# A gated delta-rule layer over 8 cores: keys before queries and values, and the gates' bias as a one-row product on TensorE

## The chip, the cores and the metric

The kernel runs on all 8 cores of one Trainium2 chip. Each core has TensorE (PE: matmuls, with PEld for its weight loads), VectorE (DVE), ScalarE (ACT), GpSimd (POOL) and SyncE (SP), which here issues the DMAs. The engines run their own instruction streams and meet at semaphores. The time is that of the slowest core, in microseconds of device time.

## The reference

Four sequences of 512 tokens with 256 features go through two layers; the change touches only the mixer of the first, a gated delta rule with 16 heads of 128. Cut to that:

```python
q = l2norm(silu(conv4(x @ Wq))) * DK ** -0.5
k = l2norm(silu(conv4(x @ Wk)))
v = silu(conv4(x @ Wv))
g = -exp(A_log) * softplus(x @ Wf1 @ Wf2 + dt_bias)   # one decay for 16 key rows
beta = sigmoid(x @ Wb)
for t in tokens:                                      # S is 128 x 128 per head
    S = S * exp(g[t])[:, None]
    S = S + k[t][:, None] * (beta[t] * (v[t] - k[t] @ S))[None, :]
    o[t] = q[t] @ S
y = rmsnorm(o * silu(x @ Wg + bg)) * norm_w           # per head
out = x + y @ Wo
```

After it come a routed expert layer, an ALiBi attention, a latent attention and a second expert layer, which both kernels compute alike.

## The kernel before, in words

Two cores share a sequence and compute the first layer twice. `delta_block` walks over four groups of four heads (`GROUPS`, `SLOTS`), with all 512 tokens of each head in four chunks of 128 (`TPB`), so a group has 16 cells (head, chunk). All engines run the same list of groups, each in an order written out by hand; `p_units` to `z_units` list, for every PSUM bank, its uses in order and the semaphore count that frees it. An engine waits only for what its next instruction needs, and what stands behind it on its list waits too.

A group consists of these stages:

- **Projections.** `project(n, g)` multiplies a head's 128 columns of V, K or Q (n from 0 to 11: values, then keys, then queries) with the tokens. ScalarE's `tap` copies the bank with the last weight of the convolution, VectorE's `conv` adds three more shifted products, ScalarE's `silu` ends it. Those of the next group run inside the current one: values in the elimination, keys and queries in the chunk chain, the last one in the next front.
- **The front.** `norm(m)` turns keys and queries, and ScalarE squares and sums them (`squares`); GpSimd's `norms` makes the factors `brk` and `cc` from the keys' sums, and `rq` from the queries'. `gates(b, c)` projects the gates of chunk b, VectorE's `add_gates` adds the bias from a tile that holds it on all 128 partitions, and ScalarE's `silu_gates` works in place in SBUF. For each of the levels 0 to 4, which pair blocks of 1, 2, 4, 8 and 16 tokens, decay factors are loaded from DRAM into `dec` (two buffers, 1 MB per level), GpSimd multiplies the keys (`scale`) and VectorE the upper halves of the queries (`scale_q`) into `KQ[level % 2]`, TensorE multiplies pairs of 32 tokens (`level`), and VectorE's `take_pairs` masks, turns and scales them. `turn_values` turns the values, and VectorE's `take_values` scales them by `brk`.
- **The elimination.** Five steps of products on TensorE (`eliminate`), subtractions on VectorE and spreading on ScalarE invert the 32-token triangles; levels 5 and 6 (`near_pairs`, `far_pairs`) are filled in. Then the joins to 64 and 128 tokens (`join_a` to `far_b`) and the turning of the decayed keys (`turn_keys`).
- **The chunk chain.** For c = 0 to 3 the state is read, corrected and updated, the output gated (`y_gated`), its mean square taken, scaled by GpSimd (`scale_y`), turned and multiplied with `Wo`. GpSimd's level 0 and 1 products for the next group stand behind `scale_y` of chunks 2 and 3.

SyncE issues the loads in order: a level's `dec` goes out when the products of two levels before have been taken from its buffer by GpSimd and by VectorE (`scaled`, `q_scaled`).

## Time and profile before

| | |
|---|---|
| median of 3 runs | 1060.34 us (1059.61 the fastest) |
| the profiled execution | 1057.47 us |
| its span on the slowest core (core 4) | 1055.7 us |
| spans of the eight cores | 1043.0 to 1055.7 us |
| busy: TensorE, its weight loads | 901.1 us (85%), 637.8 us (60%) |
| busy: VectorE, ScalarE, GpSimd | 569.6 us (54%), 439.8 us (42%), 370.7 us (35%) |
| fronts of groups 1, 2, 3 (from the first key norm to the elimination) | 197.4 to 236.1, 327.0 to 367.7, 453.3 to 492.2 us |

A busy share is a mean over stages with different limits. A row of the timeline gives start, duration, engine, line, operation, what is written from what, shapes, how many instructions were merged, and in brackets how long the engine had been idle and what it waited for; `issue` is idle time in which it waited for nothing that the profile shows. TensorE runs a product in f32 as two instructions, so a product of two 128-row parts shows as x4. The clock column gives the granted TensorE clock, 1.0 being the upper of its two levels, 2.4 GHz. The kernel's first 575 us or so are the first layer's mixer.

### The profile page before, as it was taken

The page shows a single profiled execution, that of the slowest core. Times are in us where ns is not written, and L with a number is a line of the kernel's source. Part 1 is how long each engine was busy: PE and PEld are TensorE (multiplying, and loading weights), DVE is VectorE, ACT ScalarE, POOL GpSimd, SP SyncE. Part 2 cuts the span into 40 slices and gives each one's busy share as a digit, 9 for nine tenths or more (in the row PEclk, how much of TensorE's full clock was granted, in tenths as well). Part 3 has the DMA queues.
Part 4 walks back from the last instruction along what each step waited for, and adds up shares of the span by engine and source line. Part 5 has one row for each costly group of instructions (what it writes and reads, how often), then busy time and mean ns, then how long its engine had stood idle before and what let it go on. Part 6 is the DMA issues. An engine that isn't in the chain of part 4 may idle for free. (4 is left out here: it accounts for less than half of the span.)

```text
span 1055.7 us, 23239 instructions; the slowest of 8 cores (1043.0 to 1055.7 us)
## 1 busy us (share of the span) xinstructions
PE 901.1 (85%) x9388; PEld 637.8 (60%) x9402; DVE 569.6 (54%) x1282; ACT 439.8 (42%) x1190; POOL 370.7 (35%) x321
## 2 busy tenths in 40 slices
PE   5664889969898598987977899959998999988998
PEld 3233766648765476656866555635555666666665
DVE  1858656687475874877623323359874333345333
ACT  2552554536445364553722311028872433333111
POOL 3558451796317873388712000076400000000000
PEclk9896978989699798998879899989999999999999
DMA  5447730176303653037100414024900050001331
GB/s 126 115 110 171 168 76 7 49 180 164 82 1 71 170 153 82 1 83 180 43 1 6 145 51 123 24 79 122 277 4 1 1 165 2 1 1 43 107 106 53
DMA packets 58010, 88.26 MB, mean 84 GB/s; under 512 B 8272, under 2 KB 27056, under 8 KB 57904
## 3 DMA queue, kind: packets, MB, share of 16 engines
q1 hardware_dynamic: 57632, 86.51, 31.4%
q8 instruction: 75, 1.23, 0.5%
q14 instruction: 31, 0.25, 0.1%
q10 hardware_dynamic: 272, 0.26, 0.1%
HBM read 82.56 MB, written 4.19 MB: 82 GB/s over the span
## 5 line engine op out<-in xcount | busy, mean ns | idle before, releaser
L677 POOL TENSOR_TENSOR KQ<-KT,dec 128x512 f32<-128x512 f32 x128 | 180.8, 1443 | 24.5 <-DMA dec<-decay 18.9
L939 PE MATMUL bankP<-XT,W 128*128 128x512 f32 x192 | 100.7, 652 | 19.9 <-DVE VT L1304 7.7
L825 ACT ACTIVATE Qd<-Rc 32x256 f32<-32x256 f32 x160 | 66.0, 412 | 62.2 <-DVE Rc L1448 60.4
L939 PE MATMUL bankQ<-KQ 128*32 128x32 f32 (+2 forms) x2944 | 55.3, 211 | 31.6 <-issue 24.3
L1807 PE MATMUL e_bank_d<-e_dn,e_hT 128*128 128x256 f32 (+1 forms) x288 | 77.1, 399 | 0.0
L939 PEld LDWEIGHTS bankQ<-KQ 128*32 128x32 f32 (+1 forms) x2944 | 49.3, 120 | 44.9 <-issue 34.0
L939 PEld LDWEIGHTS bankP<-XT,W 128*128 128x128 f32 x192 | 35.7, 206 | 59.7 <-issue 34.2
L1858 DVE TENSOR_TENSOR e_hT<-e_sg,e_bank_u 128x512 f32<-128x512 f32 (+2 forms) x54 | 27.1, 506 | 81.6 <-PE e_bank_u L1793 66.6
L718 POOL TENSOR_TENSOR yrs<-yms,mhalf 128x4 f32<-128x4 f32 x16 | 16.2, 1011 | 152.7 <-DVE yms L1325 152.7
L1846 ACT ACTIVATE e_sg<-e_bank_g 128x512 f32<-128x512 f32 (+1 forms) x36 | 17.7, 491 | 122.9 <-PE e_bank_g L1793 122.9
L1807 PEld LDWEIGHTS e_bank_d<-e_dn,e_hT 128*128 128x128 f32 (+1 forms) x288 | 50.1, 189 | 26.0 <-issue 21.5
L1374 DVE TENSOR_TENSOR KQ<-QT,dec 128x1024 f32<-128x1024 f32 x28 | 40.8, 1461 | 37.3 <-DMA dec<-decay 36.8
L2196 ACT ACTIVATE c_s<-c_s,c_nmax 128x512 f32<-128x512 f32 x64 | 45.9, 717 | 22.4 <-DVE c_nmax L2274 22.4
L2274 DVE CUSTOM_DVE_ANT_0 c_s<-c_bank_s,c_table 128x512 f32<-128x512 f32 x64 | 43.6, 686 | 7.7 <-remote 5.0
L2048 POOL TENSOR_SCALAR c_table<-c_dist,c_slopes 128x896 f32<-128x896 f32 x16 | 41.1, 2581 | 15.2 <-DVE c_nmax L2274 15.2
L2116 PE MATMUL c_bank_t<-ident,c_s 128*128 128x128 f32 x256 | 42.5, 290 | 2.4 <-ACT c_pT L2180 2.4
L2031 POOL MEMSET c_Vb<- 128x2048 f32 x1 | 1.8, 1806 | 121.3 <-POOLq L108 121.3
L1304 DVE SCALAR_TENSOR_TENSOR QT<-bankP,cw,QT 128x511 f32<-128x511 f32 (+2 forms) x48 | 35.8, 748 | 11.4 <-ACT QT L761 10.2
L2583 DVE COPY l_pT<-l_bank_t 128x512 f32<-128x512 f32 (+1 forms) x32 | 17.8, 558 | 40.6 <-PE l_bank_t L2458 40.6
L1304 DVE SCALAR_TENSOR_TENSOR KT<-bankP,cw,KT 128x511 f32<-128x511 f32 (+2 forms) x48 | 35.5, 747 | 4.6 <-ACT KT L761 3.5
L1304 DVE SCALAR_TENSOR_TENSOR VT<-bankP,cw,VT 128x511 f32<-128x511 f32 (+2 forms) x48 | 35.8, 745 | 3.4 <-ACT VT L761 2.3
L2116 PEld LDWEIGHTS c_bank_t<-ident,c_s 128*128 128x128 f32 x256 | 28.0, 143 | 15.2 <-issue 11.1
(318 smaller groups left out, 2095.4 us busy)
## 6 DMA issues: line engine op xcount, KB each, us to landing
dec<-decay SPq DMA_DIRECT2D x144, 256.0 KB
e_gu<-in_L_ffn_gate_up SPq DMA_DIRECT2D x18, 368.0 KB, 3.1
e_gu<-in_L_ffn_gate_up SPq DMA_DIRECT2D x9, 512.0 KB, 3.8
e_dn<-in_L_ffn_down SPq DMA_DIRECT2D x36, 128.0 KB, 3.5
l_W<-in_L_ffn_kv_wT SPq DMA_DIRECT2D x8, 512.0 KB, 9.6
decay<-KQ SPq DMA_DIRECT2D x9, 256.0 KB, 6.2
W<-in_L_attn_Wv SPq DMA_DIRECT2D x4, 512.0 KB, 7.5
W<-in_L_attn_Wk SPq DMA_DIRECT2D x4, 512.0 KB, 7.9
```

The source lines that it names most:

```text
L677: last = nc.gpsimd.tensor_tensor(out[:, v], a[:, v], b[:, v], ALU.mult)
L825: last = nc.scalar.activation(Qd[near(j), eight(h), near(j)], Rc[near(j), eight(h), :], ACT.Copy)
L939: return nc.tensor.matmul(out, lhsT, rhs, start=first, stop=last)
L1304: nc.vector.scalar_tensor_tensor(v, PU.tile(x)[:, 0:T - j], cw[:, k, SLOTS * g + b, TAPS - 1 - j:TAPS - j], v, ALU.mult, ALU.add).then_inc ...
L1374: nc.vector.tensor_tensor(up(KQ[k % 2][:, 1, :], s), up(QT[:, :], s), up(dec[:, k % 2, :], s), ALU.mult).then_inc(q_scaled, 1)
L1807: last = nc.tensor.matmul(bank_d[n % 2][:, i, :], hT[e % 2][0:q, f, t * P:(t + 1) * P], dn[j][0:q, f, :], start=(f == 0), stop=(f == FC - 1))
L1858: nc.vector.tensor_tensor(hT[e % 2][0:q, f, :], sg[f][0:q, :], bank_u[f][0:q, 0:tokens], ALU.mult).then_inc(h_ready, 1)
L2048: nc.gpsimd.tensor_scalar(table[:, h % TABLES, :], aw.dist[:, :], aw.slopes[:, h:h + 1], None, ALU.mult).then_inc(table_ready, 1)
L2116: last = nc.tensor.transpose(bank_t[u % 2][:, j * P:(j + 1) * P], s[u % R][:, j * P:(j + 1) * P], ident[:, :])
L2196: nc.scalar.activation(s[u % R][:, :], s[u % R][:, :], ACT.Exp, scale=-1.0, bias=nmax[:, u % R:u % R + 1], accum_out=sums[:, g, it, a:a + ...
L2274: nc.vector.tensor_tensor_reduce(out=s[u % R][:, :], in0=bank_s[u % SB][:, :], in1=table[:, h % TABLES, off:off + T], scale=1.0, scalar=3. ...
L2583: nc.vector.tensor_copy(pT[i][:, :], bank_t[i][:, 0:WIDTH[i]]).then_inc(t_taken, 1)
```

## The change

**Order of the projections.** Keys come first, then queries, then values. Their weights are loaded in that order, each with a semaphore of its own (`k_loaded`, `q_loaded`, `v_loaded`). Keys of the next group are projected one step earlier: `project(0)` ahead of the elimination, 1 to 3 behind its steps 0 to 2. There are two key tiles (`KTs`) and two of `cc`.

**What moves with them.** GpSimd's level 1 product of the next group goes ahead of this group's first `scale_y`, the level 0 product ahead of the last, and the key norms behind the first. TensorE's four key norms go into the joins and chunk 0, with ScalarE's squares. VectorE's `scale_q(0)` goes into chunk 3. TensorE's `level(0)` opens the next front. The last keys (`KP`) are written behind the far pairs, into `KQ[0]`. In group 0 the last two value heads (`EARLY` = 10) are projected inside the front. `Ysb` and `BY` now lie on parts of `LL` that are no longer used.

**The gates.** The product of each chunk gets a third part: a row of ones (1x128) times one row of the bias (1x512), added in the bank. `add_gates` is gone; ScalarE's `silu_gates` reads the bank and writes `gate`. The load of the bias is the same as before.

**The values.** `take_values` goes from VectorE (four instructions of 512 columns) to ScalarE (16 of 128 columns, each with its own scale).

The core of the diff:

```diff
@@ load_first
         eng.dma_start(self.cw[:, :, :, :], self.w["L0_attn_conv"]).then_inc(self.const_loaded, 16)
+        self.load_k(eng, 0)
+        self.load_q(eng, 0)
         self.load_v(eng, 0)
-        self.load_kq(eng, 0)
@@ z_units
-            order = []
+            order = [norm_of(0, m) for m in range(SLOTS)]
             for g in range(GROUPS):
-                order += [(("norm", g, 1), (squared, 2 * SLOTS * g + 2))]
                 if g:
                     order += [turn(g - 1, TPB - 1)]
...
                 order += [product(g, l, 1, 1) for l in range(SMALL)]
+                if g < GROUPS - 1:
+                    order += [norm_of(g + 1, m) for m in range(SLOTS)]
@@ sync
                 sp.wait_ge(*PU.full(("proj", grp, PRE - 1)))
                 if more:
-                    gw.load_v(sp, grp + 1)
+                    gw.load_k(sp, grp + 1)
                 for k in range(SMALL - 1, LEVELS):
                     load_decay(k)
                 if more:
-                    gw.load_kq(sp, grp + 1)
+                    gw.load_q(sp, grp + 1)
+                    gw.load_v(sp, grp + 1)
@@ gpsimd
                     if k >= 2:
                         pool.wait_ge(*QU.full(("pairs", grp, k - 2)))
                     elif grp and k:
-                        pool.wait_ge(*DU.full(("o", grp - 1, TPB - 1)))
+                        pool.wait_ge(*QU.full(("near", grp - 1, 1)))
                     elif grp:
-                        pool.wait_ge(*QU.full(("far", grp - 1, SLOTS - 1)))
+                        pool.wait_ge(*YU.full(("y", grp - 1, TPB - 1)))
...
                 pool.wait_ge(norm_ready, 2 * (grp + 1))
+                if more:
+                    pool.wait_ge(silu_done, PRE * (grp + 1) + SLOTS)
+                    scale(1, grp + 1)
                 for c in range(TPB):
+                    if more and c == TPB - 1:
+                        scale(0, grp + 1)
                     scale_y(c, grp)
-                    if more and c >= TPB - 2:
-                        pool.wait_ge(silu_done, PRE * (grp + 1) + 2 * SLOTS)
-                        scale(c - (TPB - 2), grp + 1)
+                    if more and c == 0:
+                        pool.wait_ge(bv_ready, SLOTS * (grp + 1))
+                        norms(0, grp + 1)
@@ scalar
+                    for i in range(4):
+                        t = 4 * b + i
+                        last = nc.scalar.activation(bv[:, t, :], PU.tile(x)[:, i * P:(i + 1) * P], ACT.Copy,
+                                                    scale=brk[:, t:t + 1])
...
-                    act.wait_ge(gate_added, TPB * grp + b + 1)
-                    v = chunk_of(gate[:, :, :], b)
-                    nc.scalar.activation(v, v, ACT.Silu).then_inc(gate_done, 1)
+                    nc.scalar.activation(chunk_of(gate[:, :, :], b), cells(units.tile(x)[:, :], DH), ACT.Silu
+                                         ).then_inc(gate_done, 1)
@@ tensor
-                    last = mm(units.tile(x)[:, :], XT[:, c, b * P:(b + 1) * P], W[:, 3, c, :], c == 0, c == KC - 1)
+                    mm(units.tile(x)[:, :], XT[:, c, b * P:(b + 1) * P], W[:, 3, c, :], c == 0, False)
                     if c == KC - 1:
-                        last.then_inc(units.written, 1)
+                        mm(units.tile(x)[:, :], ones[:, :], bg[0:1, :], False, True).then_inc(units.written, 1)
...
                 if more:
-                    pe.wait_ge(v_loaded, 16 * (grp + 2))
+                    pe.wait_ge(k_loaded, 16 * (grp + 2))
+                    project(0, grp + 1)
                 for l in range(SMALL):
                     eliminate(l, 0)
                     eliminate(l, 1)
-                    if more and l < SLOTS:
-                        project(l, grp + 1)
+                    if more and l < SLOTS - 1:
+                        project(l + 1, grp + 1)
@@ vector
                             conv(SLOTS + 2 * c - 1, grp + 1)
+                            if c == TPB - 1:
+                                scale_q(0, grp + 1)
```

TensorE at the start of group 1's front, from the last `Wo` product of the chunk chain. `bankQ<-KQ 32x32 x64` is a level, `bankD<-W,XT` a chunk's gates, L1011 the norms. Before:

```order
L939 MATMUL bankP0<-wo,yT1 128x256 x4
L958 MATMUL bankZ<-ident,y1_0 128x128 x4
L939 MATMUL bankP1<-XT,W 128x512 x2
L1011 MATMUL bankT<-ident,KT 128x128 x4
L1011 MATMUL bankZ<-ident,KT 128x128 x4
```

With the change (L1074 are the norms, `bankD<-bg,ones` the bias):

```order
L1009 MATMUL bankP0<-wo,yT1 128x256 x4
L1028 MATMUL bankZ<-ident,y1_0 128x128 x4
L1009 MATMUL bankQ1<-KQ0 32x32 x64
L1009 MATMUL bankP1<-XT,W 128x512 x2
L1074 MATMUL bankT<-ident,QT 128x128 x4
L1009 MATMUL bankD<-W,XT 128x512 x2
L1009 MATMUL bankD<-bg,ones 128x512
L1009 MATMUL bankQ0<-KQ1 32x32 x64
```

Level 0 now opens the front and level 1 follows the first gates; the two key norms are not there any more, and each pair of gate products has a third behind it.

GpSimd from chunk 2's `scale_y` in group 0 to the next group's norms (L718 to L723 are one `scale_y`; `KQ0<-KT,dec` is level 0's product, `KQ1<-KT,dec` level 1's). Before:

```order
L718 TENSOR_TENSOR yrs<-yms,mhalf 128x4
L720 TENSOR_TENSOR yscale<-yrs,rq 128x4
L723 TENSOR_TENSOR y1_0<-y1_0,yscale 128x512
L677 TENSOR_TENSOR KQ0<-KT,dec 128x512 x4
L718 TENSOR_TENSOR yrs<-yms,mhalf 128x4
L720 TENSOR_TENSOR yscale<-yrs,rq 128x4
L723 TENSOR_TENSOR y1_1<-y1_1,yscale 128x512
L677 TENSOR_TENSOR KQ1<-KT,dec 128x512 x4
L703 TENSOR_SCALAR ss<-sq 128x16
L704 TENSOR_TENSOR rr<-ss,mhalf 128x16
```

With the change, the same place (L748 to L753 are one `scale_y`):

```order
L748 TENSOR_TENSOR yrs<-yms,mhalf 128x4
L750 TENSOR_TENSOR yscale<-yrs,rq 128x4
L753 TENSOR_TENSOR y1_0<-y1_0,yscale 128x512
L700 TENSOR_TENSOR KQ0<-KT1,dec 128x512 x4
L748 TENSOR_TENSOR yrs<-yms,mhalf 128x4
L750 TENSOR_TENSOR yscale<-yrs,rq 128x4
L753 TENSOR_TENSOR y1_1<-y1_1,yscale 128x512
L700 TENSOR_TENSOR KQ0<-KT1,dec 128x512 x4
L700 TENSOR_TENSOR KQ1<-KT1,dec 128x512 x4
```

Level 0's product keeps its place; behind the last `scale_y` stands level 2's product at once, then level 3's, where level 1's and the key norms stood.

## Rows read from the trace of the kernel before

**Rows 1.** The page: the span, and the queue of instructions with packets and MB.

```profile
span 1055.7 us, 23239 instructions; the slowest of 8 cores (1043.0 to 1055.7 us)
...
q8 instruction: 75, 1.23, 0.5%
```

**Rows 2.** Stretches of group 2: busy time of each engine, clock, DMA.

```profile
core 4: us, PE busy (x) PEld busy (x) DVE busy (x) ACT busy (x) POOL busy (x), PEclk, DMA share, GB/s
327.00:367.70 40.70, 26.53 (x725) 19.12 (x723) 29.77 (x43) 17.52 (x83) 34.78 (x27) 0.88 0.59 145
367.70:377.20 9.50, 9.46 (x101) 8.19 (x101) 4.89 (x11) 3.55 (x9) 8.64 (x6) 0.78 1.00 247
414.00:453.30 39.30, 37.33 (x196) 27.10 (x196) 25.72 (x54) 17.98 (x50) 11.69 (x13) 0.93 0.05 12
```

**Rows 3.** Timeline of GpSimd around the front of group 2: start, duration, operation.

```profile
320.86 4.96 POOL L677 TENSOR_TENSOR KQ<-KT,dec 128x512 f32<-128x512 f32 x4
...
330.34 5.95 POOL L677 TENSOR_TENSOR KQ<-KT,dec 128x512 f32<-128x512 f32 x4
336.94 0.56 POOL L703 TENSOR_SCALAR ss<-sq 128x16 f32<-128x16 f32 x1 [0.65 <-ACT bankZ L814]
...
342.71 11.89 POOL L677 TENSOR_TENSOR KQ<-KT,dec 128x512 f32<-128x512 f32 x8 [1.60 <-DMA dec<-decay]
```

**Rows 4.** Timeline of the DMA queue and VectorE in the same front.

```profile
334.00 6.07 SPq L587 DMA_DIRECT2D dec<-decay  x8
...
331.69 2.23 DVE L1374 TENSOR_TENSOR KQ<-QT,dec 128x1024 f32<-128x1024 f32 x1 [0.15 <-issue]
...
342.66 1.23 DVE L1374 TENSOR_TENSOR KQ<-QT,dec 128x1024 f32<-128x1024 f32 x1 [4.87 <-DMA dec<-decay]
```

**Rows 5.** Timeline of TensorE in the same front and the elimination's first step.

```profile
335.00 0.60 PE L1011 MATMUL bankZ<-ident,KT 128*128 128x128 f32 x4
335.44 1.89 PE L939 MATMUL bankP<-wo,yT 128*128 128x256 f32 x8
...
346.66 0.65 PE L939 MATMUL bankQ<-KQ 128*32 128x32 f32 x32 [4.67 <-issue]
...
367.74 2.05 PE L939 MATMUL bankY<-LL,Qd 128*128 128x128 f32 x8 [2.69 <-DVE LL L1416]
...
373.35 1.88 PE L939 MATMUL bankP<-XT,W 128*128 128x512 f32 x4
...
377.17 1.16 PE L939 MATMUL bankY<-LL,Qd 128*128 128x128 f32 x8
```

**Rows 6.** TensorE's waits in groups 2 and 3: total, times, longest.

```profile
PE bankQ L939 <- issue: 10.2, 4, 4.7
...
PE bankQ L939 <- issue: 5.3, 2, 3.2
```

**Rows 7.** Timeline of GpSimd in group 1's chunk chain.

```profile
297.85 1.02 POOL L718 TENSOR_TENSOR yrs<-yms,mhalf 128x4 f32<-128x4 f32 x1 [23.66 <-DVE yms L1325]
```

**Rows 8.** Timeline: level 0's products and first elimination products of groups 0, 1, 3.

```profile
104.52 2.05 PE L939 MATMUL bankY<-LL,Qd 128*128 128x128 f32 x8 [3.93 <-DVE LL L1416]
...
191.31 4.96 POOL L677 TENSOR_TENSOR KQ<-KT,dec 128x512 f32<-128x512 f32 x4
...
236.10 2.05 PE L939 MATMUL bankY<-LL,Qd 128*128 128x128 f32 x8 [3.65 <-DVE LL L1416]
...
447.20 4.96 POOL L677 TENSOR_TENSOR KQ<-KT,dec 128x512 f32<-128x512 f32 x4
...
492.18 2.05 PE L939 MATMUL bankY<-LL,Qd 128*128 128x128 f32 x8 [3.79 <-issue]
```

**Rows 9.** Timeline of TensorE in group 1's chunk 0: a projection.

```profile
289.06 3.62 PE L939 MATMUL bankP<-XT,W 128*128 128x512 f32 x4
```

**Rows 10.** Timeline of ScalarE: a copy from PSUM with a scale.

```profile
244.55 0.69 ACT L761 ACTIVATE VT<-bankP,cw 128x512 f32<-128x512 f32 x1 [2.15 <-PE bankP L939]
```

**Rows 11.** The first weight load (KB, us to landing), and TensorE's first projection.

```profile
W<-in_L_attn_Wv SPq DMA_DIRECT2D x1, 512.0 KB, 5.5
...
20.90 3.34 PE L939 MATMUL bankP<-XT,W 128*128 128x512 f32 x4 [3.63 <-issue]
```

More of the change, by code:

```diff
@@ L373, in delta_block @@
         brk = sb("brk", [P, CELLS])
-        cc = sb("cc", [P, CELLS])
+        ones = sb("ones", [1, P])
+        ccs = [sb(f"cc{j}", [P, CELLS]) for j in range(2)]
         rq = sb("rq", [P, CELLS])
@@ L897, in body @@
                 take_keys(3)
+                if more:
+                    squares(0, grp + 1)
                 for h in range(2):
@@ L901, in body @@
                                          ACT.Copy, scale=-1.0).then_inc(r_whole, 1)
+                if more:
+                    squares(1, grp + 1)
                 for c in range(TPB):
@@ L1179, in body @@
                     y_turn(grp - 1, TPB - 1)
+                else:
+                    project(EARLY, grp)
                 gates(1, 0)
                 gates(1, 1)
[L1182 removed]
+                norm(SLOTS + 1, grp)
                 if grp:
                     y_out(grp - 1, TPB - 1)
[L1185 to L1189 removed]
+                level(2)
+                if not grp:
+                    project(EARLY + 1, grp)
+                norm(SLOTS + 2, grp)
                 for b in range(2, TPB):
@@ L1219, in body @@
                 turn_keys(3)
+                if more:
+                    norm(0, grp + 1)
                 far_a(0)
@@ L1222, in body @@
                 far_b(0)
+                if more:
+                    norm(1, grp + 1)
                 far_b(1)
@@ L1265, in body @@
                         last.then_inc(Q_written, 1)
+                    if more and c == 0:
+                        norm(3, grp + 1)
                     pe.wait_ge(*DU.free(("o", grp, c)))
@@ new lines, in scale_q @@
+            def scale_q(k, grp):
+                dve.wait_ge(dec_loaded[k % 2], loads_of(grp, k))
+                dve.wait_ge(silu_done, PRE * grp + 2 * SLOTS)
+                if k >= 2:
+                    dve.wait_ge(*QU.full(("pairs", grp, k - 2)))
+                elif grp and k:
+                    dve.wait_ge(*DU.full(("o", grp - 1, TPB - 1)))
+                elif grp:
+                    dve.wait_ge(*QU.full(("far", grp - 1, SLOTS - 1)))
+                s = 1 << k
+                nc.vector.tensor_tensor(up(KQ[k % 2][:, 1, :], s), up(QT[:, :], s), up(dec[:, k % 2, :], s),
+                                        ALU.mult).then_inc(q_scaled, 1)
```

322 lines of the change are left out of this document (172 added, 150 removed).

## The prediction

> **What bounds the kernel now.** I read the page first, then the stretches, then the clock times of single engines in one group of heads. The page gives 1055.7 us from first to last instruction on the slowest core [rows 1], in an execution of 1057.47 us, so 1.8 us lie around the span. The chain on the page covers only the experts at the end; the change touches the first layer, `delta_block`, alone, so its stretches must be read by themselves.
>
> The stretches show three kinds of work per group [rows 2]. In the front (327.0 to 367.7 us, the third of four groups) TensorE works 26.5 of 40.7 us and GpSimd 34.8. In the elimination behind it TensorE works all the time, in the chunk chain (414.0 to 453.3) 37.3 of 39.3. The front is the place with room, and it is a GpSimd and DMA stage.
>
> GpSimd's own times say why [rows 3]. It writes the decayed keys of level 0 at 320.86, then runs `scale_y`, then level 1 at 330.34 (5.95 us), then from 336.94 the key norms, and only at 342.71 levels 2 and 3, for which it waited on a load. Level 2's load was issued at 334.00 [rows 4]: it needs VectorE's product of the queries for level 0, which ran from 331.69 for 2.23 us, because the queries are projected last. The load was in 8.7 us after its issue. From 342.71 on there is little slack: levels 2 and 3 take 11.89 us, level 4 follows, then TensorE's level 4 and VectorE's `take_pairs(4)`, and the elimination starts at 367.74 [rows 5], 25.0 us later.
>
> One more thing stands there. TensorE stops in the middle of levels, where the program waits for nothing: in this front four times, 10.2 us in all and 4.7 at most, in group 3 twice for 5.3 [rows 5, 6]. A level is a dense run of small products, many instructions in little time. Queue 8, of kind instruction, moved 75 packets and 1.23 MB [rows 1], 16 KB each, through the DMA engines that the `dec` loads keep full. I read these stops as instructions that arrive late. Today most of that time lies under GpSimd's work.
>
> **The change, part by part.** *Keys first.* Keys are projected during the elimination, so their product for level 1 can run before the chunk chain, where GpSimd idles 23.66 us [rows 7], and their norms between two `scale_y`. Both are covered; without the cover they cost 5.95 and some 4.2 us. Level 0 stays: its product must wait until the last chunk has read the buffer, and it stands behind the `scale_y` of chunk 2, so it starts at 320.86 as before. It takes 4.96 us alone; beside a VectorE product of the same kind it takes 5.95 [rows 3, 4], so it ends at 326.8. The query product for level 0 now runs inside the last chunk. Level 2's load goes out at 326.3 at the earliest and is in 8.7 us later, at 335.0 instead of 342.7. **GpSimd's chain starts 7.7 us earlier**; followed as before it puts the elimination at 360.0.
>
> *TensorE's list in the front* is filled from the other side. Between 327.0 and 367.7 it works 26.5 us [rows 2]. Add two projections: `project(11)`, which began before 327.0, and `project(0)` of the next group, 1.8 us each (373.35, 1.88 us [rows 5]). Take off four key norms, 0.44 each, from 335.00 to the next row at 335.44 [rows 5]. Add the bias: four one-row products of 512 columns. No row has one contraction row; a projection is two products of 512 columns, so 0.9 each from above, and the small products of a level (32 instructions in 0.65 us [rows 5]) make it a few hundredths from below. In columns, of which it has 512, it is nearest to the projection: 0.86 each, 3.4 us. Sum: 26.5 + 1.8 + 1.8 - 1.8 + 3.4 = 31.7 us. From level 0's start at 326.8 that gives 358.5 without one stop. The Trainium skill (TensorE: Matmul & The Clock Gate, "Why this matters for your kernels") says that a single product with 32 contraction rows takes as long as one with 128; by it the bias costs the full 0.9 each, 3.6 us.
>
> *Stops.* Level 1 now comes 5 us after level 0 and level 2 some 9 us after that, so instructions have time to arrive; levels 3 and 4 close up. I allow 2.5 us of the 5.3 to 10.2 seen: elimination at 358.5 + 2.5 = **361.0** instead of 367.74, **6.7 us** in group 2. That is 40.1 us from the start of level 0's product, against 44.8 in group 1 (191.31 to 236.10 [rows 8]): 4.7 there. In group 3 nothing is projected, 38.3 against 45.0 (447.20 to 492.18 [rows 8]): 6.7. The Trainium skill (Runtime: NRT & Kernel Launch, "Instruction fetch mechanics") calls the price of crossing a 16 KB block of instructions mostly hidden; the trace's 4.7 us disagree. By that rule the front would end at GpSimd's bound, 360.0.
>
> *The first step of the elimination.* Behind the idle time (2.69 us) a bank of its products takes 2.05 us against 1.16 in the next step, and the granted clock of the stretch is 0.78 against 0.93 in the chunk chain [rows 2, 5]: part of it ran at the lower of the two levels. If the front is dense the clock stays up; step 0 to step 1, 9.4 us now (367.74 to 377.17), takes four banks, a projection and the near pairs at full speed, 3.7 + 1.8 + 2.0 = 7.5. Gains 1.9, and about 2.9 in groups 1 and 3.
>
> *The rest of a group.* `project(3)` leaves step 3: up to 1.8 us, but VectorE's convolution of 2.3 us sits there too; I take 0.7. Four key norms enter the tail. Two stand between the first product of chunk 0 and its state update, where the clock is low (a projection takes 3.62 us [rows 9]), 0.95 us together; one costs 0.5 ahead of the far joins, one lies in a wait: -1.5. The squares, `take_values` and the SiLU from PSUM fall to ScalarE, in its waits: a copy of 512 columns from PSUM with a scale takes 0.69 us [rows 10]. VectorE loses eight instructions of about 0.65 us in the front, where it was not last: nothing.
>
> *Group 0.* Today the elimination starts at 104.52 [rows 8]. With keys first GpSimd is free for it at 51.8, but level 1 overwrites tiles that must be stored first, near 58.8. Then 5.95, key norms 5, level 2 at 69.8 to 75.8, TensorE's level 2, `project(11)` until 79; only then the queue issues the key weights and level 4's load, 8 us. Level 4's product 87 to 93, elimination at 98.9 by the 5.85 us seen in group 2. Another 1.5 us less, since the first weights to be loaded were in after 5.5 us, at 14.4, while TensorE waited for all three until 20.9 [rows 11]. Gain 7.1, plus 2.1 in step 0: 9.2.
>
> **Sum.** 9.2 + (4.7 + 2.9) + (6.7 + 1.9) + (6.7 + 2.9) = 35.0; three times 0.7 - 1.5 takes 2.4. 32.6 us off 1057.47 leaves 1024.9 for an execution like the profiled one. The median of the runs shown is 2.9 us above it: forecast 1028.
>
> **Rivals.** *No stops.* The front ends at GpSimd's 360.0, 1 us less per group, and the rest of `project(3)` comes through: 6 us, 1022. For it: levels 0, 1 and 2 move apart. Against: every front of the trace has stops.
>
> *Instructions become the bound*, as nothing hides the stops any more. At 8 us per front the elimination stands at 366.5: group 1 loses 0.9, groups 2 and 3 gain 1.2 each, half of the clock's gain stays (3.8), group 0 keeps 9.2, the tails take 2.4: 12 us, 1048. For it: 10.2 us in group 2, with more idle time than the new front has.
>
> *Slower than before.* The same place one step on: each of five levels waits 4.7 us, 23 us per front; the elimination stands at 381.9. It decides from about 11 us per front, where 32.6 us and the clock's share are eaten; at 23 us groups 1 to 3 lose 16, 14 and 14, against 9.2 - 2.4: 1098. No front showed more than 10.2.
>
> *Shared port.* GpSimd's moved products could slow VectorE in the tail, as its 1.23 us product took 2.23 beside one [rows 4]. 1 us per tail is 3 us, 1031. The Trainium skill (GPSIMD Engine Reference, "1. Specifications") limits this to VectorE instructions with two SBUF inputs or in a two-port mode; by that rule only `scale_q` counts, whose price is in the sum.
>
> **How the numbers follow.** Forecast 0.46, shared port 0.06, no stops 0.18, instructions as the bound 0.25, slower 0.05. The range reaches from below the third to the middle of the fourth, 1014 to 1048; the bias at 0 instead of 3.4 us per front lies in it. A measurement of this kernel tells about 2% from no change, here 1039. The first three lie below it and a fifth of the fourth: faster 0.74. Slower by over 2% needs 18 us of stops per front: 0.03. Same 0.23.
>
> **What would show it.** GpSimd's level-2 product right behind `scale_y(3)`, 14 us after level 0's start (now 21.9); 40 us from there to the elimination; TensorE over 31 of some 34 us busy in the front; the first bank of the elimination near 1.1 us; bias instructions like those of a projection. It is wrong if the stops of a front add to over 5 us, if the clock is low there, or if `take_values` on ScalarE holds `project(0)` back.

## The result, and the profile after the change

| | before | with the change |
|---|---|---|
| median, first comparison | 1062.28 us | 1072.54 us |
| ratio, 95% interval | | 1.010 [1.007, 1.013] |
| median, second comparison, later | 1068.11 us | 1068.80 us |
| ratio, 95% interval | | 1.003 [0.998, 1.008] |
| the profiled execution, its span | 1057.47, 1055.7 us | 1063.91, 1061.4 us |

No change by the measure of 2%, and nowhere near the 1028 us that were forecast. Ratios are taken from fast executions alone, while the medians given here are over all, with the slow ones in which some cores show a lower granted clock. The page of the changed kernel:

```profile
span 1061.4 us, 23386 instructions; the slowest of 8 cores (1045.5 to 1061.4 us)
...
PE 917.7 (86%) x9434; PEld 630.6 (59%) x9434; DVE 556.0 (52%) x1250; ACT 459.3 (43%) x1254; POOL 369.0 (35%) x322
...
q8 instruction: 75, 1.23, 0.5%
...
L700 POOL TENSOR_TENSOR KQ<-KT,dec 128x512 f32<-128x512 f32 x128 | 182.4, 1457 | 93.2 <-DMA dec<-decay 75.5
L1009 PE MATMUL bankP<-XT,W 128*128 128x512 f32 x192 | 110.6, 706 | 41.0 <-DVE KT L1394 30.1
```

The last line is the one to stop at. The projections (`bankP<-XT,W`) now idle 41.0 us ahead of themselves, 30.1 of them for VectorE's convolution of the keys. In the kernel before it was 19.9 us:

```profile
L939 PE MATMUL bankP<-XT,W 128*128 128x512 f32 x192 | 100.7, 652 | 19.9 <-DVE VT L1304 7.7
```

To see where time went, I took six marks of each group from each core's timeline and formed the mean over the eight cores: E, the first product of elimination step 0; the first of step 1; J, the first near join; C, chunk 0's first product; y and Y, the state products of chunks 1 and 3. In us:

| | before | changed | conv_early | proj_back | g0_queue | before_conv_late | early_k_again | level1_late |
|---|---|---|---|---|---|---|---|---|
| start of E, group 0 | 102.5 | 100.6 | 101.6 | 98.0 | 93.1 | 101.9 | 95.7 | 96.9 |
| Y to E (end of chain and front), groups 1 to 3 | 51.5 | 44.5 | 45.2 | 43.8 | 43.9 | 51.6 | 45.2 | 44.9 |
| step 0, groups 0 to 2 | 9.5 | 7.4 | 7.5 | 8.2 | 8.0 | 9.6 | 7.4 | 7.6 |
| step 1 to J, groups 0 to 2 | 23.4 | 33.8 | 23.4 | 23.8 | 24.0 | 33.6 | 22.6 | 22.4 |
| J to y, groups 0 to 2 | 22.8 | 20.3 | 23.3 | 24.3 | 24.3 | 27.0 | 22.1 | 22.3 |
| y to Y, groups 0 to 2 | 20.6 | 22.9 | 21.3 | 21.1 | 21.1 | 20.6 | 21.9 | 20.8 |
| end of the first layer | 569.3 | 568.7 | 546.1 | 543.2 | 537.8 | 612.1 | 534.9 | 534.9 |

(The other columns are the experiments below.) The changed kernel wins 7.0 us in each of three fronts, 2.1 in step 0 and 2.5 from J to y; it loses 10.4 behind step 1 and 2.3 from y to Y, and its first layer ends where it did before. Each column is one profiled execution. A second one of the changed kernel (`after_again`, below) ended its first layer 7 us later with the same code, so smaller differences in the last row show nothing by themselves.

The stretches of group 2 on core 5, which answer to [rows 2]; columns: stretch, busy of TensorE, its loads, VectorE, ScalarE, GpSimd, clock, DMA share, GB/s. First the front, then step 0, then steps 1 to 4.

```profile
329.40:364.70 35.30, 32.80 (x724) 19.70 (x725) 24.86 (x34) 18.09 (x69) 25.95 (x19) 0.90 0.68 184
364.70:372.20 7.50, 7.50 (x102) 6.14 (x100) 4.71 (x11) 4.27 (x10) 6.23 (x5) 1.00 0.95 260
372.20:405.40 33.20, 24.17 (x490) 18.63 (x489) 17.61 (x45) 17.22 (x44) 18.01 (x18) 0.85 0.21 59
```

TensorE works 32.8 of 35.3 us in the front (26.5 of 40.7 before), step 0 runs at full clock, and then it works only 24.2 of 33.2 us, in the stage that it had filled. GpSimd and TensorE in that front, answering to [rows 3, 5]:

```profile
323.44 5.95 POOL L700 TENSOR_TENSOR KQ<-KT,dec 128x512 f32<-128x512 f32 x4
...
337.76 11.87 POOL L700 TENSOR_TENSOR KQ<-KT,dec 128x512 f32<-128x512 f32 x8 [4.51 <-DMA dec<-decay]
350.46 11.84 POOL L700 TENSOR_TENSOR KQ<-KT,dec 128x512 f32<-128x512 f32 x8 [0.83 <-DMA dec<-decay]
```

```profile
334.39 1.88 PE L1009 MATMUL bankD<-W,XT 128*128 128x512 f32 x4
336.20 1.12 PE L1009 MATMUL bankD<-bg,ones 1*128 1x512 f32 x2
337.25 1.30 PE L1009 MATMUL bankQ<-KQ 128*32 128x32 f32 x128
...
358.70 1.00 PE L1009 MATMUL bankQ<-KQ 128*32 128x32 f32 x94 [1.73 <-issue]
...
364.75 1.05 PE L1009 MATMUL bankY<-LL,Qd 128*128 128x128 f32 x8
...
372.15 1.16 PE L1009 MATMUL bankY<-LL,Qd 128*128 128x128 f32 x8
...
374.93 1.06 PE L1009 MATMUL bankZ<-LL,Qd 128*128 128x128 f32 x8
379.98 2.88 PE L1009 MATMUL bankP<-XT,W 128*128 128x512 f32 x4 [3.99 <-DVE KT L1394]
...
392.08 3.78 PE L1009 MATMUL bankP<-XT,W 128*128 128x512 f32 x4 [3.72 <-DVE KT L1394]
```

Level 2's product comes 14.3 us behind level 0's, the elimination 41.3 us behind it, one stop of 1.73 us is left. But when step 1 is done at 376, TensorE stands 4 us ahead of `project(2)`, runs it and the diagonal at the lower clock (2.88 us against 1.88), and does the same again ahead of `project(3)`. VectorE in the same place, core 5 too:

```profile
377.15 0.54 DVE L1511 TENSOR_TENSOR LL<-LL,bankZ 128x384 f32<-128x384 f32 x1
377.62 2.30 DVE L1394 SCALAR_TENSOR_TENSOR KT<-bankP,cw,KT 128x511 f32<-128x511 f32 x3
384.70 0.76 DVE L1468 COPY_PREDICATED Aqc<-near_eye,bankQ 128x512 f32<-128x512 int32 x1 [4.78 <-PE bankQ L1009]
```

This gives the theory. `bankP` has two buffers, used in turn (a ring of two), and the bank for `project(l)` is free when `conv(l-2)` is done. The change moved `project(l+1)` behind step l, but VectorE still does `conv(l-1)` behind its products of step l. So TensorE's in-order queue waits through VectorE's products and a 2.3 us convolution, and step l+1 stands behind the projection. Before, `project(l)` behind step l needed `conv(l-2)`, which had been done one step earlier. The rival is that the stretch grew for another reason: more work, the bias, late instructions or the clock.

### The profile page after: what moved, and what is told of

Read it like the earlier page. It is cut to its first block and busy times, and to the rows that moved or that the text cites. A ratio compares the mean times of both kernels' runs of the same rounds, so it can differ in the third digit from the quotient of the medians.

```text
span 1061.4 us, 23386 instructions; the slowest of 8 cores (1045.5 to 1061.4 us)
## 1 busy us (share of the span) xinstructions
PE 917.7 (86%) x9434; PEld 630.6 (59%) x9434; DVE 556.0 (52%) x1250; ACT 459.3 (43%) x1254; POOL 369.0 (35%) x322
## 5 line engine op out<-in xcount | busy, mean ns | idle before, releaser
L1009 PE MATMUL bankP<-XT,W 128*128 128x512 f32 x192 | 110.6, 706 | 41.0 <-DVE KT L1394 30.1
L1009 PEld LDWEIGHTS bankP<-XT,W 128*128 128x128 f32 x192 | 38.4, 221 | 80.1 <-issue 34.8
L1454 DVE TENSOR_TENSOR KQ<-QT,dec 128x1024 f32<-128x1024 f32 x28 | 47.2, 1688 | 30.6 <-DMA dec<-decay 27.1
L2271 ACT ACTIVATE c_s<-c_s,c_nmax 128x512 f32<-128x512 f32 x64 | 46.0, 719 | 22.9 <-DVE c_nmax L2349 22.9
L2349 DVE CUSTOM_DVE_ANT_0 c_s<-c_bank_s,c_table 128x512 f32<-128x512 f32 x64 | 43.6, 686 | 7.1 <-PE c_bank_s L2183 5.7
L748 POOL TENSOR_TENSOR yrs<-yms,mhalf 128x4 f32<-128x4 f32 x16 | 16.2, 1011 | 76.2 <-DVE yms L1415 76.0
L2658 DVE COPY l_pT<-l_bank_t 128x512 f32<-128x512 f32 (+1 forms) x32 | 17.8, 558 | 41.3 <-PE l_bank_t L2533 41.3
```

The source lines that it names most:

```text
L1009: return nc.tensor.matmul(out, lhsT, rhs, start=first, stop=last)
L1454: nc.vector.tensor_tensor(up(KQ[k % 2][:, 1, :], s), up(QT[:, :], s), up(dec[:, k % 2, :], s), ALU.mult).then_inc(q_scaled, 1)
L2271: nc.scalar.activation(s[u % R][:, :], s[u % R][:, :], ACT.Exp, scale=-1.0, bias=nmax[:, u % R:u % R + 1], accum_out=sums[:, g, it, a:a + ...
L2349: nc.vector.tensor_tensor_reduce(out=s[u % R][:, :], in0=bank_s[u % SB][:, :], in1=table[:, h % TABLES, off:off + T], scale=1.0, scalar=3. ...
```

## Experiments

**1. `conv_early`: mend the hand-over.** The changed kernel with

```diff
-                    if more and l:
-                        conv(l - 1, grp + 1)
+                    if more and l < SLOTS:
+                        conv(l, grp + 1)
```

> The changed kernel with one edit: in the elimination VectorE does the convolution of head l right behind its products of step l, no longer behind those of step l+1. Theory A (bank hand-over): the changed kernel loses its gain because project(l+1) now stands behind elimination step l on TensorE and needs the bank that conv(l-1) frees, which VectorE does one step too late; the 30.1 us of PE bankP <- DVE KT waits in the first layer fall below 8 us, the stretch from elimination step 1 to the near joins shrinks from 34 us to 24 or 25 us in groups 0 to 2, and the time falls by 24 to 30 us below the changed kernel, to about 1043 us. Theory B (the stretch is longer because TensorE has more work there, or because its instructions arrive late or its clock is low): the waits get another name, the stretch stays over 31 us and the time stays within 6 us of the changed kernel.

Median 1049.45 us (1043 were expected), ratio to before 0.986 [0.981, 0.991]. TensorE's waits in the first layer on core 5 (total, times, longest), first the changed kernel, then this one:

```profile
PE bankP L1009 <- DVE KT L1394: 30.1, 8, 6.4
```

```profile
PE bankP L1009 <- DVE QT L1394: 8.0, 7, 2.4
PE bankP L1009 <- DVE KT L1394: 7.6, 2, 6.4
```

The stretch from step 1 to the joins is 23.4 us again and the first layer ends 22.6 us earlier. The theory stands; the rival falls. The projection and the diagonal behind the wait run at the upper clock again (1.88 and 1.30 us; in the changed kernel the projection took 2.88):

```profile
354.48 1.06 PE L1009 MATMUL bankZ<-LL,Qd 128*128 128x128 f32 x8
355.37 1.88 PE L1009 MATMUL bankP<-XT,W 128*128 128x512 f32 x4
357.19 1.30 PE L1009 MATMUL bankQ<-QT,KT 128*32 128x32 f32 x128
```

**2. `before_conv_late`: make the same fault in the kernel before.**

```diff
-                    if more and l:
-                        conv(l - 1, grp + 1)
+                    if more and l > 1:
+                        conv(l - 2, grp + 1)
...
+                if more:
+                    conv(SLOTS - 1, grp + 1)
                 turn_inverse()
```

> The kernel before with one edit: VectorE does the convolution of head l one elimination step later (behind its products of step l+2, the fourth one after the last step). So project(l) needs a bank that VectorE frees only behind its products of the same step: the relation that the changed kernel has, without any other part of the change. Theory A (bank hand-over) expects the stretch from elimination step 1 to the near joins to grow from about 23 to 32 us or more in groups 0 to 2, TensorE's waits on bankP <- DVE KT or VT to rise by about 25 us, and the time to rise by 20 to 30 us, near 1080. If only something else in the change lengthens that stretch, the time stays within 6 us of the kernel before.

Median 1104.13 us, ratio 1.035 [1.004, 1.067].

```profile
PE bankP L939 <- DVE VT L1304: 30.5, 8, 6.4
```

In the kernel before, the same line:

```profile
PE bankP L939 <- DVE VT L1304: 7.6, 2, 6.4
```

Without any other part of the change the stretch grows from 23.4 to 33.6 us, with the same 30 us of wait. The 6.4 us at the very start are in both. The first layer grew by 42.8 us, more than the 20 to 30 expected: the last convolution now stands ahead of `turn_inverse`, and J to y is 4.2 us longer, a cost of this edit alone.

**3. `proj_back`: take the early projections back.** The changed kernel with

```diff
-                    project(0, grp + 1)
                 for l in range(SMALL):
...
-                    if more and l < SLOTS - 1:
-                        project(l + 1, grp + 1)
+                    if more and l < SLOTS:
+                        project(l, grp + 1)
```

and ScalarE's taps one step later again.

> The changed kernel with its key projections back at their old places: no project(0) ahead of the elimination, project(l) behind step l, ScalarE's tap of it one step later; keys are still first. Theory A: project(l) again needs only conv(l-2), so the stretch from elimination step 1 to the near joins goes back to about 24.5 us (project(2) and project(3) included), the front keeps its gain less the 1.8 us of project(0) (1.8 us shorter still), and the time falls by 22 to 28 us below the changed kernel, to about 1045 us. Theory B (the other edits of the change lengthen the stretch): the stretch stays over 31 us and the time moves by less than 6 us.

Median 1048.65 us, ratio 0.987 [0.978, 0.995]; the first layer ends 25.5 us earlier than in the changed kernel. The stretch is 23.8 us, and the front keeps its gain (43.8 us against 44.5; 1.8 less was expected, 0.7 came). Against `conv_early`, where the early projections stay and don't wait, the layer ends 2.9 us earlier. No gain from projecting early shows, then. A likely reason, not tested apart: what they save behind the elimination `project(0)` takes in the dense front.

**4, 5, 6. The bias.** `bias_dve` is the changed kernel with the bias on VectorE again, `bias_only` the kernel before with the one-row products and the SiLU from PSUM alone, `keys_only` is `proj_back` with the bias on VectorE. The core of it, in `gates`:

```diff
-                    mm(units.tile(x)[:, :], XT[:, c, b * P:(b + 1) * P], W[:, 3, c, :], c == 0, False)
+                    last = mm(units.tile(x)[:, :], XT[:, c, b * P:(b + 1) * P], W[:, 3, c, :], c == 0, c == KC - 1)
                     if c == KC - 1:
-                        mm(units.tile(x)[:, :], ones[:, :], bg[0:1, :], False, True).then_inc(units.written, 1)
+                        last.then_inc(units.written, 1)
```

> The changed kernel with the bias of the gates again added by VectorE and the SiLU in place, no one-row products. If the price of the bias on TensorE is what its durations say, 4 products of about 1.05 us per group on the path of the front, the time falls by up to 4 x 4.2 = 17 us; if the front is then held by GpSimd's products or by VectorE's four additions of 0.65 us each, it falls by 4 to 8 us. Theory A expects the larger part to be hidden in the front: 4 to 8 us faster than the changed kernel, with the stretch from elimination step 1 to the near joins unchanged at 34 us. Theory B (the bias is what eats the gain): 15 us or more.

> The kernel before with only the bias and SiLU part of the change: the one-row products on TensorE, ScalarE's SiLU from PSUM, VectorE's four additions gone; the order values, keys, queries stays. There TensorE has room in the front (26.5 of 40.7 us busy), so theory A expects it within 4 us of the kernel before, on either side. If the bias is what eats the gain (theory B), it is 10 to 17 us slower than the kernel before.

> Keys first without the rest: the changed kernel with its key projections at the old places (as proj_back) and the bias again added by VectorE (as bias_dve). If the one-row products cost what they cost in the kernel before (4.2 us per front), it is 10 us or more faster than proj_back, near 1038. If GpSimd and its loads hold the new front, as they did when the bias alone was taken back in the changed kernel, it is the same as proj_back within 3 us or slower by 2 to 5 us because VectorE's four additions stand among its products.

Ratios to before: `bias_dve` 1.013 [1.009, 1.018], `bias_only` 1.012 [1.006, 1.019], `keys_only` 0.984 [0.965, 1.004]. `bias_dve` missed my expectation of 4 to 8 us: it is no faster than the changed kernel, its fronts (Y to E) are 47.7, 47.9 and 43.5 us against 44.8, 45.4 and 43.4. `bias_only` missed it as well and came out as B had it there, 1.2% slower, some 13 us: its three fronts are 55.4, 54.9 and 55.3 us against 51.0, 52.0 and 51.6, on average 3.7 longer, near the 4.2 us that four products cost. (Its first layer ends 6.3 us later in the profiled execution; the rest of the 13 us isn't accounted for.) GpSimd in `bias_only` waits for TensorE's pairs:

```profile
352.31 11.93 POOL L679 TENSOR_TENSOR KQ<-KT,dec 128x512 f32<-128x512 f32 x8 [4.17 <-PE bankQ L947]
```

In the order of before TensorE is thus on the path of the front, in spite of 14 us without work in it. Its stops count in that: between level 0 and the elimination they were 8.4, 7.7 and 7.0 us here, against 5.7, 8.1 and 5.5. The edit also moves ScalarE's SiLUs ahead of some squares, but TensorE waits for no bank of the gates in that front on core 5.

In the new order the products cost nothing in the fronts of groups 1 to 3: the fronts of `keys_only` (43.9, 44.0, 44.0) and `proj_back` (43.7, 44.1, 43.7) are equal. In group 0 they even seem to help: the elimination starts at 104.7 us in `bias_dve` (100.6 in the changed kernel) and at 102.3 in `keys_only` (98.0 in `proj_back`), where TensorE's stops are also longer (4.6 and 5.2 us against 0.8 and 1.3). `keys_only` ends its first layer 8.9 us behind `proj_back`. Why was not looked into. Why `bias_dve` gets longer in groups 1 and 2 was not settled either; on core 5 in group 2 level 2 starts 15.2 us behind level 0, not 14.3, and `project(0)` takes 3.75 us, not 2.83.

**7. `g0_queue`: group 0.** The changed kernel gains 1.9 us up to the first elimination, where 7.1 were forecast. GpSimd, then the DMA queue in group 0 of the changed kernel:

```profile
73.23 5.74 POOL L700 TENSOR_TENSOR KQ<-KT,dec 128x512 f32<-128x512 f32 x4 [1.41 <-PE bankQ L1009]
91.38 11.88 POOL L700 TENSOR_TENSOR KQ<-KT,dec 128x512 f32<-128x512 f32 x8 [12.41 <-DMA dec<-decay]
```

```profile
81.52 0.39 SPq L272 DMA_DIRECT2D W<-in_L_attn_Wk  x1
82.01 18.12 SPq L607 DMA_DIRECT2D dec<-decay  x11
```

The queue waits for `project(11)` ahead of the key weights, and level 4's load stands behind them. `proj_back` with this in the queue's list:

```diff
+                if not grp:
+                    load_decay(SMALL - 1)
                 sp.wait_ge(*PU.full(("proj", grp, PRE - 1)))
                 if more:
                     gw.load_k(sp, grp + 1)
-                for k in range(SMALL - 1, LEVELS):
+                for k in range(SMALL - 1 if grp else SMALL, LEVELS):
                     load_decay(k)
```

> The changed kernel with its key projections at the old places (as the run proj_back) and one more edit in group 0: the queue issues level 4's load ahead of the key weights, whose load stands behind project(11). In proj_back the elimination of group 0 starts at 98.0 us, mean of the cores. If level 4's load in front of which the weights stand sets that start, it moves to 91 to 94 us and the time falls by 4 to 6 us against proj_back, to about 1043; if TensorE's list (project(10), project(11), the values) is what ends last there, it stays at 96 to 98 us and the time within 2 us.

Median 1038.02 us, ratio 0.973 [0.957, 0.989]. The elimination of group 0 starts at 93.1 us, 4.9 earlier than in `proj_back`: the load set that start.

**8. `small_loads`: what TensorE's stops are.** In `load_rows` of the kernel before:

```diff
-                    sp.dma_start(dec[:, k % 2, b * T:(b + 1) * T], src).then_inc(dec_loaded[k % 2], 16)
+                    n = P if grp else T
+                    sp.dma_start(dec[:, k % 2, b * T:b * T + n], src[:, :, 0:n]).then_inc(dec_loaded[k % 2], 16)
```

> The kernel before with the loads of the decay rows cut to a quarter of their bytes in groups 1 to 3 (the first 128 of 512 columns of each head; the rest of the tile keeps older values, so this part of the computation is left out). It tests the reading that TensorE's stops in the middle of a level are instructions that arrive late because the decay loads fill the DMA engines. If so, the stops of the fronts of groups 1 to 3 (4 to 10 us each) shrink to less than 2 us each, and GpSimd's waits for dec go as well: the fronts get 5 to 9 us shorter and the time falls by 15 to 25 us. If the stops have another cause (the instructions' own packets, or TensorE's sequencer), they stay at 4 us or more per front while the waits for dec go, and the time falls by less than 12 us.

This leaves out the decay of the other columns in groups 1 to 3. Median 1053.66 us, ratio 0.986 [0.954, 1.017], inconclusive as a time; the first layer ends 8.0 us earlier. The stops (`bankQ <- issue`, between level 0 and the elimination, mean over the cores) in groups 0 to 3 are 4.3, 2.8, 3.8, 2.6 us against 4.3, 5.7, 8.1, 5.5 before. Where the loads are cut they halve; in group 0, where they are not cut, they stay. That is between the two cases that were expected (under 2 us, or 4 and more). So the loads have a part in them, but a part is left that this doesn't explain, and that the stops are instructions which arrive late is not shown.

**9 to 13. GpSimd beside VectorE, and repeats.** Two things were left: J to y is shorter in the changed kernel than in the mended ones, and y to Y longer. VectorE and GpSimd behind the elimination of group 1 in `conv_early`:

```profile
255.41 1.70 DVE L1541 COPY R<-Rc 32x512 f32<-32x512 f32 x4
257.14 4.71 DVE L1549 COPY Aqk<-Aqc 32x512 f32<-32x512 f32 x4
```

```profile
257.30 5.67 POOL L700 TENSOR_TENSOR KQ<-KT,dec 128x512 f32<-128x512 f32 x4
```

Four copies of the same size take 1.70 us without a GpSimd product beside them and 4.71 beside GpSimd's last key product. In the changed kernel the late elimination had put the copies behind that product, so it did not meet them. There its level 1 product met chunk 1 instead. GpSimd, then VectorE, in group 1 of the changed kernel:

```profile
293.90 4.95 POOL L700 TENSOR_TENSOR KQ<-KT,dec 128x512 f32<-128x512 f32 x4 [15.81 <-PE bankQ L1009]
```

```profile
295.71 1.13 DVE L1611 SCALAR_TENSOR_TENSOR U<-bankY,cc,bv 128x128 f32<-128x128 f32 x4 [0.20 <-PE bankY L1009]
297.29 0.36 DVE L1413 TENSOR_TENSOR yms<-ysum,rq 128x4 f32<-128x4 f32 x1 [0.44 <-ACT ysq_junk L997]
297.68 1.20 DVE L1415 TENSOR_SCALAR yms<-yms 128x4 f32<-128x4 f32 x1
```

An instruction on 128x4 elements takes 1.20 us instead of 0.17. The four ahead of it, which read `bankY` in PSUM, take 1.13 us, as they do in `conv_early`:

```profile
277.71 1.13 DVE L1611 SCALAR_TENSOR_TENSOR U<-bankY,cc,bv 128x128 f32<-128x128 f32 x4 [0.20 <-PE bankY L1009]
```

There GpSimd's level 1 product had run from 271.50 to 276.44, ahead of them.

`k_last_wait` is `g0_queue` with one line ahead of GpSimd's last product, `early_k_wait` the same on `conv_early` with group 0's order:

```diff
                 pool.wait_ge(*QU.full(("far", grp, SLOTS - 1)))
+                pool.wait_ge(aqk_spread, grp + 1)
```

> The kernel of the run g0_queue with one wait more: GpSimd starts its last product of the decayed keys in a group only when VectorE has made its copies into R and Aqk behind the elimination. In g0_queue 16 copies into R take 13.7 us on the slowest core, 859 ns each, where they took 414 ns each in the changed kernel; they run beside that GpSimd product. Theory A (the two engines hinder each other on these copies): R and Aqk copies take 410 to 430 ns each, the stretch from the near joins to chunk 0's first product shrinks by 1 to 2 us in groups 0 to 2, and the time falls by 2 to 5 us against g0_queue. Rival (the copies are long for another reason, or GpSimd's later product then delays the next load and level 1's product into chunk 1): the copies stay long, or VectorE's small additions in chunk 1 take over 1 us each and the time is the same or up to 4 us longer.

> The kernel of the run conv_early (early projections kept, VectorE's convolution one step earlier) with group 0's load order of g0_queue and the wait of k_last_wait. Theory A: copies into R and Aqk fall from 664 and 907 ns to 410 to 430 ns each, so the stretch from the near joins to chunk 1's state product shrinks from 24.7, 22.9 and 22.2 us to 20 to 21 us in groups 0 to 2; with 5 us from group 0's start the first layer ends 10 to 13 us earlier than in conv_early (546.1 us), the time is near 1037. Rival: only group 0's start moves, 5 us.

The copies, in `g0_queue` and then in `k_last_wait` (busy, mean ns of one):

```profile
L1540 DVE COPY R<-Rc 32x512 f32<-32x512 f32 x16 | 13.7, 859 | 0.2
```

```profile
L1541 DVE COPY R<-Rc 32x512 f32<-32x512 f32 x16 | 6.6, 413 | 0.2
```

They fall to 413 ns, and J to y falls from 24.3 to 23.3 us. The kernel before took 1074.8 to 1163.1 us in this comparison, so there is no ratio. `k_last_wait` took 1050.57 us, with some cores at a granted clock of 0.90, where 2 to 5 us less than `g0_queue` (1038.02) were expected; that expectation missed. `early_k_wait` (1040.77 us) ended its first layer at 531.3 us, 14.8 earlier than `conv_early`. So it ran again, beside the changed kernel, with `level1_late`, which also moves the level 1 product:

```diff
-                if more:
-                    pool.wait_ge(silu_done, PRE * (grp + 1) + SLOTS)
-                    scale(1, grp + 1)
                 for c in range(TPB):
...
                     if more and c == 0:
+                        pool.wait_ge(silu_done, PRE * (grp + 1) + SLOTS)
+                        scale(1, grp + 1)
                         pool.wait_ge(bv_ready, SLOTS * (grp + 1))
```

> The changed kernel once more, unchanged. Open is whether the 2.9 us by which the first expert block, whose code is the same, took longer in its first profile (112.3 against 109.4 us, means of the cores) belongs to the change: if it does, it is there again; if it belongs to the one execution, it is 109 to 111 us. Theory A expects the first layer at 565 to 571 us again, with 30 us of TensorE's waits on bankP <- DVE KT, and a time 0 to 1.3 per cent above the kernel before.

> The kernel of the run early_k_wait again (early projections, VectorE's convolution one step earlier, group 0's load order, GpSimd's last product behind the copies), beside the changed kernel. Its first layer ended at 531.3 us, mean of the cores, against 568.7 us in the changed kernel; if that difference is the kernel's, the time is 33 to 40 us below the changed kernel's and 2.5 to 4 per cent below the kernel before.

> The kernel of the run early_k_wait with GpSimd's product of level 1 for the next group behind scale_y(0) in chunk 0, no longer ahead of it. In the changed kernel and in early_k_wait VectorE's TENSOR_SCALAR of four elements (L1415 and L1418) takes 298 ns in the mean against 170 ns elsewhere, single ones over 1 us, and the stretch from chunk 1's to chunk 3's state product is 23.5 us where that happens and 20.8 us where it does not. Theory A (VectorE waits there for the GpSimd product beside it): the mean goes back to 170 ns, that stretch is 20.8 us in groups 0 to 2, and the time falls by 2 to 5 us. Rival (the product, now 3 us later, meets other VectorE work or holds the norms behind it back): the stretch stays over 21.5 us or another one grows by as much.

| | median | ratio to before |
|---|---|---|
| `after_again` | 1068.80 us | 1.003 [0.998, 1.008] |
| `early_k_again` | 1037.12 us | 0.969 [0.958, 0.979] |
| `level1_late` | 1037.56 us | 0.967 [0.957, 0.976] |

`early_k_again` and `level1_late` are the only runs whose whole interval lies more than 2% below the kernel before. Two repeats show how far one execution can be trusted: the first layer of `after_again` ended at 575.7 us, where 565 to 571 were expected and 568.7 had been seen, and that of `early_k_again` at 534.9, not 531.3. The stretch behind step 1 is 33.7 us in `after_again`, as in the first (33.8).

In `level1_late` the small instruction is back at 170 ns in the mean, and y to Y is 20.8 us in all three groups, so theory A holds for the place. In the time it can't be told from `early_k_again`: the intervals overlap, and both first layers end at 534.9 us. The line of `early_k_again`, then of `level1_late`:

```profile
L1418 DVE TENSOR_SCALAR yms<-yms 128x4 f32<-128x4 f32 x16 | 3.7, 234 | 0.5
```

```profile
L1417 DVE TENSOR_SCALAR yms<-yms 128x4 f32<-128x4 f32 x16 | 2.7, 170 | 0.5
```

The expert block behind the first layer took 110.1 us in `after_again` (109.4 before, 112.3 in the first profile of the changed kernel): most of the 2.9 us there belonged to one execution, not to the change.

**14. `vals_dve`: the values on VectorE again**, on `g0_queue`.

> The kernel of the run g0_queue with one part of the change undone: the values are multiplied by their norms on VectorE again, two behind the pairs of level 3 and two behind those of level 4, no longer on ScalarE. My forecast was that this move is worth nothing on its own, since either engine waits there: within 3 us of g0_queue. If the move was worth something, because VectorE's pairs of level 3 and 4 end the front, the front of each group gets 1.3 us longer per pair of multiplications that stands ahead of the last pairs, 3 to 5 us in all.

1059.31 us, also without a ratio, with most cores at a granted clock of 0.90 to 0.92. Its fronts (44.6, 44.2, 44.2) are 1.4 us longer in all than those of `g0_queue` (43.6, 44.3, 43.7), less than the 3 to 5 us of the second case and within what two executions differ by. The time says nothing on the values.

## Why the prediction was wrong

It forecast 1028 us (1014 to 1048) and gave 0.74 to faster; measured were 1072.5 and 1068.8. The step that failed is the one on the projections behind the elimination's steps, taken to gain 0.7 us per group; they cost about 10 us per group instead. Step by step:

- **GpSimd's chain, 7.7 us earlier; elimination 40.1 us behind level 0: right.** 14.3 and 41.3 us.
- **TensorE's list of 31.7 us: right in sum**, 32.8 us. The bias was under-sized: 1.05 us from its start to the next row, not 0.86, 4.2 us per front and not 3.4. The Trainium skill's rule (TensorE: Matmul & The Clock Gate, "Why this matters for your kernels"), by which the prediction had 0.9, came nearer; the trace shows 0.15 us more per product.
- **Stops of 2.5 us per front: too cautious.** Between level 0 and the elimination they are 0.3, 0.6 and 0.6 us in the mean of the cores. The rival "no stops" had the better reading. The prediction set the trace against the "mostly hidden" of the Trainium skill (Runtime: NRT & Kernel Launch, "Instruction fetch mechanics"). In the order of before the 8.1 us of group 2 disagree with it only if they are late instructions, which the small loads support in part; in the new order the trace agrees.
- **Gain of the fronts 4.7, 6.7, 6.7: right in size**, 6.2, 6.6, 8.2 with the end of the chain. **Step 0 in 7.5 us: right** where a projection stands in it, 7.4. The gains beside it were 2.3 us in group 1 and 0.7 in group 3, not 2.9 each: in group 3 TensorE waits 2.31 us for ScalarE's `Qd` ahead of step 1 (core 5).
- **"`project(3)` leaves step 3 ... I take 0.7": the step that failed.** It counted what the moved projection no longer costs and never asked who frees its bank. Steps 1 to 4 did not lose 0.7 but grew by 9.1, 11.2 and 10.8 us; on core 5 in group 2 this is 7.7 us of waits for `conv`, and rows behind them at the lower clock. The page of before already names VectorE's convolution as the largest single cause of the projections' idle time (7.7 of 19.9 us, above), and the prediction itself named "VectorE's convolution of 2.3 us" in that place. No rival covered it; "slower" was built on stops.
- **Group 0, gain 7.1: wrong, 1.9.** The mechanism (level 4's load behind the key weights) was named; its terms were too small. The queue got past `project(11)` at 81.5 us, not 79, and the load was in at 91.4, not 87, and TensorE still had level 4, the values and `project(0)` behind it. Experiment 7 shows the lever: 4.9 us.
- **Tail -1.5: the number came out in `proj_back` and `g0_queue`** (J to y 24.3 us against 22.8), but not by the mechanism, the four key norms, alone. With the copies clear of GpSimd it is 23.3 us (`k_last_wait`), and with the early projections as well 21.4 (`early_k_wait`), less than before. In the changed kernel it is 20.3. What the norms cost is not shown, and that the number fitted is in part luck.
- **Shared port, 0.06: real, but elsewhere.** Besides `scale_q` (28 of them take 1.69 us in the mean on the page, 1.46 before) copies and small instructions are held up: y to Y grew by 2.3 us. Both of these run from SBUF to SBUF, while four instructions that read PSUM take 1.13 us beside the product as without it. That fits the rule of the Trainium skill (GPSIMD Engine Reference, "1. Specifications") that was weighed, but not the prediction's use of it: it counted `scale_q` alone, though the rule also names VectorE instructions in a two-port mode. Whether the copies ran in one no trace shows.
- **The first reading, "a GpSimd and DMA stage": half wrong** for the kernel before. `bias_only` shows TensorE on the path of its front, stops included.

The hand-over of the bank cost 22.6 us: with it mended alone (`conv_early`) the layer ends 23.2 us before the old one. With the projections back and group 0's queue in another order (`g0_queue`) it is 31.5 us. That this is near the sum of 32.6 is partly luck: it takes an edit of the queue that the change doesn't have, and its terms differ (the fronts gave 23.0 us and not 18.1, step 0 of groups 1 to 3 3.6 us and not 7.7).

## What to carry to other kernels

When an instruction moves on an in-order queue, list what it waits for, and find where the releaser stands on its own queue, before counting what the move saves: a buffer ring of two turns a move of one step on one engine into a wait of one step, unless the releaser moves along. A busy share well below one does not take an engine off the path, as the 14 us of empty time in the old front did not. Where two engines' lists are closed up, look again at which pairs now run side by side.

## What the runs showed of the hardware

- VectorE copies of 32x512 in SBUF take 414 ns alone and 1.18 us each, in the mean of four, beside a GpSimd product; GpSimd's four took 5.67 us instead of 4.95. A VectorE instruction on 128x4 elements took 1.20 instead of 0.17 us, so it was late by nearly one whole GpSimd instruction (1.24). The Trainium skill (SBUF — State Buffer, "Who interferes with whom") calls the port pair that the two share an exclusive lock. That the smallest instruction was held up longest (1.03 us, the copies 0.77) agrees with it.
- A one-row product of 512 columns in f32 costs 1.05 us, more than the 0.91 of one with 128 rows (half of a projection's 1.81).
- TensorE's stops between level 0 and the elimination went from 5.7, 8.1 and 5.5 us per front to under 1 us with the same 75 instruction packets, when the levels moved apart. The cause stays open: the loads moved as well.
